# An audio tower on one core: loops of the second and the expert stage written out, rows of all experts loaded at once

## The diff under test

The second stage's 20 rounds are written out one after the other in the programs of TensorE, ScalarE, VectorE and GpSimd, and so are the eight rounds of the expert stage; all addresses and counts that a loop's register gave are constants now. Every expert has its own buffer of rows: two as before, and fourteen in the memory of `h` and `u2`, which nothing reads any more by then. The rests have eight buffers, in tiles of the first stage. All loads are issued without a wait between them. The turned rows and their PSUM banks have two buffers, the results three, the rests' results two. The rests go ahead of their two experts. The small addition ahead of each group of indirect DMAs is left out. SyncE's own loop in the second stage stays.

```diff
+RES = 3
         rows = [sb(f"rows{i}", [P, EM, ROW]) for i in range(2)]
-        ut = sb("ut", [P, EM, P])
-        res = [sb(f"res{i}", [P, EM, P]) for i in range(2)]
...
-        rest = sb("rest", [P, ROW])
+        for old in (h, u2):
+            rows += [old[:, i * row_w:(i + 1) * row_w].rearrange("p (m c) -> p m c", m=EM) for i in range(7)]
+        ut = [sb(f"ut{i}", [P, EM, P]) for i in range(2)]
+        res = [sb(f"res{i}", [P, EM, P]) for i in range(RES)]
+        rest = [old[:, 0:ROW] for old in (sq, std, rstd, sq2, std2, rstd2, u1, vin)]
...
+        def straight(body, depth):
+            for u in range(U + depth):
+                body(u, u % 2)
...
-            def load_rows(t, par):
-                e = 2 * t + par
-                need(sp, "res_ready", e - 1)
-                need(sp, "where_ready", e - 1)
-                sp.dma_start(rows[par][:, :, :],
-                             slots[bass.ds(e * CAP, EM * P), :].rearrange("(p m) c -> p m c", m=EM))\
-                  .then_inc(s[f"rows{par}"], 16)
+            def load_rows(e):
+                sp.dma_start(rows[e][:, :, :],
+                             slots[e * CAP:e * CAP + EM * P, :].rearrange("(p m) c -> p m c", m=EM))\
+                  .then_inc(s[f"rows{e}"], 16)
...
-            load_rows(0, 0)
-            load_rows(0, 1)
-            load_rest(0)
-            with sp.Fori(1, E // 2) as t:
-                load_rows(t, 0)
-                load_rows(t, 1)
-                load_rest(t)
+            load_rest(0)
+            load_rows(0)
+            load_rows(1)
+            for t in range(1, E // 2):
+                load_rest(t)
+                load_rows(2 * t)
+                load_rows(2 * t + 1)
...
-            def gate_dmas(n):
-
-                need(pool, "turn_ready", n + 1)
-                pool.tensor_tensor(turn[:, 0:1], turn[:, 1:2], turn[:, 1:2], ALU.add).then_inc(s["turn_ready"], 1)
...
-            with pool.Fori(0, E // 2) as t:
-                scatter(t, 0)
-                scatter(t, 1)
-                scatter_rest(t)
+            for t in range(E // 2):
+                scatter_rest(t)
+                scatter(2 * t)
+                scatter(2 * t + 1)
...
-            units(pe, body, 4)
+            straight(body, 4)
...
-            with pe.Fori(1, E // 2) as t:
-                expert(t, 0)
-                expert(t, 1)
-                expert_rest(t)
+            for t in range(E // 2):
+                expert_rest(t)
+                expert(2 * t)
+                expert(2 * t + 1)
...
-            units(act, body, 4)
+            straight(body, 4)
...
-            units(dve, body, 4)
+            straight(body, 4)
...
+            def finish(e):
+                own = res[e % RES]
+                dve.wait_ge(s["expert_y"], e + 1)
+                if e >= RES:
+                    dve.wait_ge(s[f"done{e % RES}"], e // RES * (16 * EM))
```

More of the change, by code:

```diff
@@ L66 @@
 WB_IN = 16 * 9
-PADS = 2 * 4 + 6
+PADS = 2 * 4 + 4 + 2
 R_STEPS = 9
@@ L213, in bass_audio_tower_kernel @@
             pay_u slot_ready plain_ready plain_out0 plain_out1 sent0 sent1
-            rows0 rows1 rowsT ut_ready expert_y res_mm res_ready where_ready done0 done1
-            rest_in restT rest_ut_ready rest_y rest_mm rest_ready rest_where_ready rest_done""".split()
+            rowsT ut_ready expert_y res_mm res_ready where_ready done0 done1 done2
+            rest_cleared restT rest_ut_ready rest_y rest_mm rest_ready rest_where_ready rest_done0 rest_done1""".split()
+        names += [f"rows{e}" for e in range(E)] + [f"rest_in{t}" for t in range(E // 2)]
         s = {n: sem(n) for n in names}
@@ L374, in _ @@
             pool.memset(attn[:, :, :, :], 0.0).then_inc(s["pads_ready"], 1)
-            pool.memset(rest[:, :], NOWHERE).then_inc(s["pads_ready"], 1)
-            pool.memset(rest_res[:, :], 0.0).then_inc(s["pads_ready"], 1)
+            for t in rest_res:
+                pool.memset(t[:, :], 0.0).then_inc(s["pads_ready"], 1)
             pool.memset(rest_ut[:, :, :], 0.0).then_inc(s["pads_ready"], 1)
             pool.wait_ge(s["pads_ready"], PADS)
-            pool.memset(turn[:, :], 0.0).then_inc(s["turn_ready"], 1)
@@ L380, in _ @@
-            pool.wait_ge(s["turn_ready"], 1)
-            def gate_dmas(n):
-                need(pool, "turn_ready", n + 1)
-                pool.tensor_tensor(turn[:, 0:1], turn[:, 1:2], turn[:, 1:2], ALU.add).then_inc(s["turn_ready"], 1)
[L387 to L404, removed]
@@ L406, in _, with send @@
-            pool.wait_ge(s["prefilled"], 16 * FILLS)
[L407 to L414, removed]
+            def send(y):
+                yp = y % 2
+                pool.wait_ge(s["pay_u"], y * NT + NT)
+                if y >= 2:
+                    pool.wait_ge(s[f"plain_out{yp}"], y // 2 * 32)
+                pool.tensor_tensor(plain[yp][:, :, :], pay[yp][:, :, 0:P], pay[yp][:, :, P:2 * P], ALU.add)\
+                    .then_inc(s["plain_ready"], 1)
+                pool.wait_ge(s["slot_ready"], y + 1)
+                pool.wait_ge(s["plain_ready"], y + 1)
+                for m in range(NT):
+                    pool.indirect_dma_start(
+                        out=slots, out_offset=bass.IndirectOffsetOnAxis(ap=slot[yp][:, m:m + 1], axis=0),
+                        in_=pay[yp][:, m, :], in_offset=None, bounds_check=E * CAP - 1, oob_is_err=False)\
+                        .then_inc(s[f"sent{yp}"], 16)
@@ L415, in scatter @@
+            pool.wait_ge(s["pick_ready"], 1)
+            for t in rest:
+                pool.memset(t[:, :], NOWHERE).then_inc(s["rest_cleared"], 1)
+            pool.wait_ge(s["prefilled"], 16 * FILLS)
+            for y in range(U):
+                send(y)
+            def scatter(e):
+                pool.wait_ge(s["res_ready"], e + 1)
+                pool.wait_ge(s["where_ready"], e + 1)
                 for m in range(EM):
                     pool.indirect_dma_start(
-                        out=out, out_offset=bass.IndirectOffsetOnAxis(ap=where[par][:, m:m + 1], axis=0),
@@ L418, in scatter @@
-                        in_=res[par][:, m, :], in_offset=None, bounds_check=NTOK - 1, oob_is_err=False)\
-                        .then_inc(s[f"done{par}"], 16)
+                        out=out, out_offset=bass.IndirectOffsetOnAxis(ap=where[:, e, m:m + 1], axis=0),
+                        in_=res[e % RES][:, m, :], in_offset=None, bounds_check=NTOK - 1, oob_is_err=False)\
+                        .then_inc(s[f"done{e % RES}"], 16)
             def scatter_rest(t):
-                need(pool, "rest_ready", t + 1)
@@ L423, in scatter_rest @@
-                need(pool, "rest_where_ready", t + 1)
-                gate_dmas(U + 3 * t + 2)
+                pool.wait_ge(s["rest_ready"], t + 1)
+                pool.wait_ge(s["rest_where_ready"], t + 1)
                 pool.indirect_dma_start(
-                    out=out, out_offset=bass.IndirectOffsetOnAxis(ap=rest_where[:, 0:1], axis=0),
-                    in_=rest_res[:, :], in_offset=None, bounds_check=NTOK - 1, oob_is_err=False)\
-                    .then_inc(s["rest_done"], 16)
+                    out=out, out_offset=bass.IndirectOffsetOnAxis(ap=rest_where[:, t:t + 1], axis=0),
+                    in_=rest_res[t % 2][:, :], in_offset=None, bounds_check=NTOK - 1, oob_is_err=False)\
+                    .then_inc(s[f"rest_done{t % 2}"], 16)
@@ L440, in _ @@
+            for i in range(2):
+                pool.wait_ge(s[f"rest_done{i}"], 16 * (E // 4))
         @block.tensor
@@ L665, in body, with weights @@
                     mm.then_inc(s["ranks"], 1)
-            units(pe, body, 4)
+            straight(body, 4)
             pe.wait_ge(s["h3"], U)
[L672 to L678, removed]
+            def weights(e):
+                return wexp[:, e, :]
@@ L679, in expert @@
+            def expert(e):
+                pe.wait_ge(s[f"rows{e}"], 16)
+                if e >= 2:
+                    pe.wait_ge(s["ut_ready"], e - 1)
                 for m in range(EM):
-                    mm = pe.transpose(bk[0][:, m * P:(m + 1) * P], rows[par][:, m, 0:P], const("ident"))
+                    mm = pe.transpose(bk[e % 2][:, m * P:(m + 1) * P], rows[e][:, m, 0:P], const("ident"))
                 mm.then_inc(s["rowsT"], 1)
-                need(pe, "ut_ready", e + 1)
-                need(pe, "res_mm", e)
+                pe.wait_ge(s["ut_ready"], e + 1)
+                if e >= 2:
+                    pe.wait_ge(s["res_mm"], e - 1)
@@ L684, in expert @@
                 for m in range(EM):
-                    mm = pe.matmul(bk[2][:, m * P:(m + 1) * P], ut[:, m, :], weights(e), start=True, stop=True)
+                    mm = pe.matmul(bk[2 + e % 2][:, m * P:(m + 1) * P], ut[e % 2][:, m, :], weights(e),
+                                   start=True, stop=True)
                 mm.then_inc(s["expert_y"], 1)
-            def weights(e):
-                return wexp[:, bass.ds(e, 1), :].rearrange("p e f -> p (e f)")
```

(73 more changed lines are left out.)

27 lines of the change are left out of this document (11 added, 16 removed).

## What the kernel has to compute

```python
h = tok(x)                                # mean of three convolutions (4, 8, 16 frames) + position
h = h + ssm(layernorm(h))                 # diagonal complex state space, as a convolution over time
h = h + ffn0(layernorm(h))                # one of 16 experts for a whole sequence, by softmax and argmax
h = h + attn(layernorm(h))                # gated linear attention, see below
h = h + ffn1(layernorm(h))                # switch layer, see below

def attn(x):                              # relu q, k; sigmoid a
    s = a_t[:, :, None] * s + k_t[:, :, None] * v_t[:, None, :]
    z = a_t * z + k_t
    y = einsum('bi,bij->bj', q_t, s) / (sum(q_t * z) + 1e-6)

def ffn1(xf):                             # 16 experts, each takes its first 564 tokens
    probs = softmax(xf @ switch_w.T + switch_b)
    route_probs, routes = max(probs), argmax(probs)
    pos = running count of each token within its expert
    y = expert_w[routes] @ xf + expert_b[routes]
    return where(pos < 564, y, xf) * route_probs
```

## Baseline

| what | value |
|---|---|
| time, median of three runs | 728.22 us |
| profiled execution, its own time | 727.37 us |
| its span | 725.5 us |
| TensorE, VectorE, ScalarE, GpSimd busy | 71%, 61%, 41%, 24% of the span |
| second stage, from the first expert matmul to the last scatter's issue | about 230 to 610 us |
| expert stage, from the first to the last scatter's issue | 622 to 718 us |
| indirect DMAs of the second and of the expert stage | 64 and 72 |

### Profiler output for the unedited kernel

The page is one execution under the profiler, slowest core; times in us unless marked ns, Lnnn a source line. Parts: engine busy times, 40 slices in busy tenths (PEclk is TensorE's granted clock), DMA queues, the critical chain, the costliest instruction groups (busy, mean ns, idle before and its releaser), DMA issues. The chain is left out here.

```text
span 725.5 us, 15661 instructions
## 1 busy us (share of the span) xinstructions
PE 517.2 (71%) x5090; PEld 319.9 (44%) x5090; DVE 444.2 (61%) x2067; ACT 296.4 (41%) x652; POOL 176.8 (24%) x213
## 2 busy tenths in 40 slices
PE   5799999999963578788768767677677650666560
PEld 2344444444412345555555535455455550545450
DVE  5736363545442369999968869687798741343440
ACT  1132323232311536666656737476465552111110
POOL 2000000000000000233233312323133243588784
PEclk9999999999975669998978979899898655655555
DMA  4232121214200000011110101101000002344420
GB/s 139 64 128 94 47 94 47 94 47 140 74 0 20 10 9 9 28 51 43 50 32 24 38 21 37 34 20 38 17 24 24 22 24 85 101 116 146 129 82 2
DMA packets 27511, 40.02 MB, mean 55 GB/s; under 512 B 5633, under 2 KB 21210, under 8 KB 27200
## 3 DMA queue, kind: packets, MB, share of 16 engines
q1 hardware_dynamic: 21648, 32.38, 14.4%
q0 software_dynamic: 5376, 6.64, 2.8%
q10 hardware_dynamic: 432, 0.38, 0.2%
HBM read 19.60 MB, written 26.34 MB: 63 GB/s over the span
## 5 line engine op out<-in xcount | busy, mean ns | idle before, releaser
L452 PE MATMUL pair<-xin,wconv 128*128 128x470 f32 x256 | 114.1, 571 | 8.6 <-DMA ssm_out<-in_ssm_out 8.6
L395 POOL TENSOR_TENSOR plain<-pay 128x512 f32<-128x512 f32 x16 | 20.3, 1271 | 335.0 <-ACT pay L831 335.0
L401 POOL DMA_INDIRECT slots<-pay,slot x64 | 73.4, 1146 | 23.6 <-issue 23.6
L452 PEld LDWEIGHTS pair<-xin,wconv 128*128 128x128 f32 x256 | 49.7, 195 | 63.1 <-issue 54.5
L562 PE MATMUL pair<-u,wqkav 128*128 128x470 f32 x96 | 61.1, 724 | 22.2 <-ACT ffn L768 17.5
L524 PE MATMUL pair<-qs,k 128*32 128x32 f32 x2560 | 46.1, 206 | 33.7 <-DVE near L1079 33.6
L416 POOL DMA_INDIRECT out<-res,where x64 | 63.7, 995 | 18.1 <-issue 15.6
L524 PEld LDWEIGHTS pair<-qs,k 128*32 128x32 f32 x2560 | 34.3, 118 | 58.9 <-DVE near L1079 40.5
L1260 DVE SCALAR_TENSOR_TENSOR res<-bexp,rows,pair 128x128 f32<-128x128 f32 x64 | 18.0, 343 | 66.3 <-DMA out<-res,where 46.1
L1071 DVE TENSOR_TENSOR qs<-qs,prod 128x128 f32<-128x128 f32 x192 | 51.7, 270 | 4.6 <-PE pair L533 4.4
L1074 DVE TENSOR_TENSOR k<-k,prod 128x128 f32<-128x128 f32 x192 | 51.8, 270 | 0.2 <-issue 0.2
(11 more groups left out here) (224 smaller groups left out, 1160.7 us busy)
## 6 DMA issues: line engine op xcount, KB each, us to landing
slots<-empty SPq DMA_DIRECT2D x15, 580.5 KB, 4.1
rows<-slots SPq DMA_DIRECT2D x16, 516.0 KB, 3.6
xin<-in_x SPq DMA_DIRECT2D x15, 249.0 KB, 3.0
wsel<-in_we SPq DMA_DIRECT2D x32, 64.0 KB, 1.9
out<-plain SPq DMA_DIRECT2D x16, 128.0 KB
out<-plain SPq DMA_DIRECT2D x16, 107.0 KB
wexp<-in_wexp SPq DMA_DIRECT2D x1, 1024.0 KB, 5.0
bexp<-in_bexp SPq DMA_DIRECT2D x1, 1024.0 KB, 7.1
```

What stands on the lines that cost most here:

```text
L395: pool.tensor_tensor(plain[yp][:, :, :], pay[yp][:, :, 0:P], pay[yp][:, :, P:2 * P], ALU.add)\
L401: pool.indirect_dma_start(out=slots, out_offset=bass.IndirectOffsetOnAxis(ap=slot[yp][:, m:m + 1], axis=0), in_=pay[yp][:, m, :], in_offse ...
L452: mm = pe.matmul(psH[par][:, 0:W], wconv[:, j, :], xin[par][:, :, 2 * j:2 * j + L], start=(j == 0), stop=(j == TAPS - 1))
```

## Expected

The prediction took VectorE to bound the second stage and GpSimd's issue of 72 scatters the expert stage. 24 us for the jumps and 4 us for the expert stage, 28 us off 728.2, gave 700 us, range 692 to 708 us.

## Measured

Faster: a run takes 3.8% less time than it did.

The changed kernel takes 698.27 us, the median of four runs (697.83 to 699.49), and the kernel before 726.47 us beside it (721.89 to 729.76). The ratio is 0.9619, with a 95% interval of 0.956 to 0.9677. The profiled execution took 698.4 us, with a span of 696.6 us, 28.9 us less than before.

A forecast was written before the change was run, and what follows sets the result against it.

The forecast's parts named there:

- 24 us for the jumps: Second stage, VectorE: four jumps back of its loop lose about 6 us each, 24 us, all on VectorE's path.
- 4 us for the expert stage: Expert stage: about 4 us go, by the 24 additions left out and a few late results.
- The engine is waiting for its own next instruction.: Second stage, loop's edge: VectorE idles 5.33 us with no releaser but "issue"; nothing in the data holds it.
- a loop of this size costs this: Second stage: VectorE's loop runs five times and pays about 6 us at each of four edges; written-out rounds show no gap.
- the subtraction of 91.4 us: Expert stage: 72 scatters at 1.27 us need 91.4 us of the stage's 95 us, so about 4 us go.
- the forecast's 0.05 us each: Expert stage, GpSimd: a scatter and the step to the next take 1.32 us with the small addition between, 1.27 without.
- All loads at once: Expert stage: loading all rows early only takes waits off engines that are ahead of GpSimd anyway.
- The rival: Expert stage: 16 loads crowd the scatters to 1.7 us, 31 us longer, about 731 us; no chance of its own given.

## Looking back

### Why the prediction was right, and its split was not

The main cause: VectorE's loop of the second stage lay so that the engine had to fetch its code anew at each of four jumps back, idle for 5.3 to 5.5 us each time, and writing the rounds out takes the jumps away. With VectorE alone put back into its loop the changed kernel took 726.15 us; with TensorE and ScalarE put back and VectorE written out it took 698.65 us.

- The forecast was 700 us, 28 us less than 728.2 us, and 698.27 us was measured, 28.2 us less than the 726.47 us beside it. That the sum held so closely is luck: its two terms, 24 us for the jumps and 4 us for the expert stage, were each about 3 us off, in opposite directions.
- **The jumps, forecast at four times 6 us, 24 us in all.** The stretch from the second stage's first attention round to the last scatter to the slots fell from 354.2 to 327.0 us, so this term was 27.2 us. The step that was short is the price of one jump. The forecast took it from a count of instructions in stretches laid across the jump. By the starts of VectorE's rounds, two rounds with a jump took 44.5 us before and two written-out rounds take 38.1 us: 6.4 us a jump, 25.6 us for four, and another 1.0 us on the last pair, which has no jump after it (39.1 us). Of the 6.4 us, 5.3 to 5.5 are VectorE's idle time. In the pairs behind a jump the rest comes after it: the granted clock was 0.78 in the round behind a jump and 1.00 in the same round written out, and one group of four products took 1.93 us instead of 1.06. The first pair, with no jump ahead of it, is as long, and its second round had 0.91 where the written-out one had 1.00; what the clock costs was not tried by itself.
- **"The engine is waiting for its own next instruction."** Right. In the 6.3 us around a jump three packets of instructions arrive, and with no jump but with addresses still taken from a register the kernel takes 699.80 us. With the loop moved so that nothing was fetched at its jumps, VectorE's idle time there was gone.
- **Taken for granted: that a loop of this size costs this.** Not so. With 50 idle instructions more at the start of VectorE's program, which move the loop from instruction 705 to 755, the kernel before, loops and all, takes 701.35 us; written out in the second stage alone it takes 701.31 us. The Trainium skill says in "Runtime: NRT & Kernel Launch", under "Instruction fetch mechanics", that a taken branch whose target is no longer in the engine's window of code has to wait for a fetch. The traces agree, by the fetches at the jumps and by their absence once the loop is moved. The same section of the Trainium skill puts a refill at 16 KiB. On that the measurement decides: the packets with VectorE's and ScalarE's instructions have 8 KB here (0.20 MB in 25 packets), and only TensorE's have 16 KB (0.29 MB in 18).
- **The expert stage, forecast at 4 us.** It gave 1.1 us (116.9 to 115.8 us from the last scatter to the slots to the end). Its pace was read rightly: with 16 of the 72 scatters left out the kernel took 676.75 us, 1.34 us less for each. The step that failed is the subtraction of 91.4 us, for 72 scatters at 1.27 us, from 95 us. The 95 us were the length of the stretch that was read; from the first issue to the last one it was 94.0 us before. Now it is 96.1 us, with 3.2 us of idle time, where 0.3 is usual, between the first rest's scatter and expert 0's, and 2.5 us by which scatters took longer than 0.97 us (1.8 us before). The rests put first let the stream begin 3.2 us earlier, and that gap eats it up: with the rests after their experts the stream is 92.8 us long, 1.2 us less than before the change, and the stage takes 115.9 us. What is left are the additions: put back, they cost 1.3 us, as the forecast's 0.05 us each says, though kernels with the same expert stage differ by up to 1.1 us.
- **All loads at once** neither fed nor held up the stage, as forecast: with the loads held back as before the kernel took 697.78 us. The rival, scatters crowded by the loads up to 731 us, did not come about, though the median load into `u2` took 12.7 us to land instead of 3.6.
- About 2 us between the changed kernel (698.27 us) and the one with only the second stage written out (701.31 us) lie ahead of the second stage, in code that is the same in both; what they come from was not settled. In eleven traces with nearly the same code there the second stage begins between 252.8 and 256.2 us, so differences of this size between kernels are not shown to come from their edits.

### What to carry to other kernels

When an engine sits idle at a loop's edge and the profile names nothing but "issue", look at the instruction packets around the edge before unrolling anything. A loop that fits can stay a loop: here 50 idle instructions ahead of it brought all that 20 written-out rounds brought in the second stage (701.35 and 701.31 us). Edits far ahead of such a loop move it too, so a change that shifts code can gain or lose much by this alone: the kernel gained 26 us on VectorE and another one lost 16.5 us on ScalarE. And a stage paced by one engine's issue, as the 72 scatters are, gained nothing here from more buffers or earlier loads; fewer issues did shorten it, and an earlier first one by 1.8 us in its trace, which the whole time did not resolve.

### What the runs showed of the hardware

- VectorE and ScalarE get their instructions in packets of 8 KB (25 packets, 0.20 MB), one for each 128 instructions passed, on DMA queue 14. A loop of 298 instructions on VectorE that touched four such pieces fetched five packets a turn; moved onto three pieces it fetched none between 365 and 520 us. On ScalarE a loop of 301 instructions on three pieces jumped back for nothing, and on four it was idle for 4.2 to 4.5 us at a jump and the kernel took 16.5 us longer. All four cases agree with an engine that keeps four pieces, the one fetched ahead among them: an estimate from these cases, four times 8 KB or 32 KB. A short loop whose target lies near the end of its piece, as it does in both costly cases, was not tried.
- TensorE's loop, of more than 275 loads and as many products a round, fetched one packet of 16 KB on its queue 8 between 365 and 520 us, against 18 in the changed kernel, where TensorE is written out. So it keeps a loop of over 1,000 instructions, where VectorE fetched one of 298 anew. Its jumps cost nothing: with the loops of TensorE and ScalarE put back and VectorE written out the kernel took 698.65 us.
- At a jump the fetches come one after the other: VectorE was idle from 415.0 to 420.4 us and its packets started at 415.95 and 418.55 us, though queue 14 was busy for only 1.5% of the 16 DMA engines' time.
- An indirect DMA of 128 rows of 512 bytes takes GpSimd 0.97 us and 0.30 us to the next one, whatever the loads do beside it. Some take 1.06 to 1.33 us; the profile then mostly names VectorE's conversion of the row numbers just before them. What holds them was not tried.
